# VectorE takes over the first LayerNorm's inverse roots, and gelu goes back to PSUM, in a graph and expert layer kernel

## Chip, core and metric
One core of one Trainium2 chip. The metric is the device time of one execution in microseconds; of several runs the median is told, and one further execution was profiled.

## What is computed
12500 nodes with 256 features each, 200000 edges sorted by destination. First x = x + relu((agg + f) @ W), where f = layernorm(x) and agg[n] is the sum of f[src] over the edges that end in n. Then x = x + ffn(layernorm(x)): a router picks two of eight experts for every node, and the layer adds the weighted outputs.

```python
def _layernorm(x, axis=-1, eps=1e-05):
    m = jnp.mean(x, axis=axis, keepdims=True)
    v = jnp.var(x, axis=axis, keepdims=True)
    return (x - m) / jnp.sqrt(v + eps)
...
agg = jax.ops.segment_sum(feat[src], dst, num_segments=N_NODES)
h = jax.nn.relu((agg + feat) @ weight1)
...
for e in range(E):
    h = jax.nn.gelu(tokens @ w1[e] + b1[e], approximate=False)
    y = h @ w2[e] + b2[e]
    out = out + combine[:, e:e + 1] * y
```

## The kernel before
The nodes are padded to 98 tiles of 128 rows. The work has three stages.

**First LayerNorm (batches).** 14 batches of 7 tiles, four buffers. Every engine walks the batches with `over_batches`: the first four batches written out, a loop of two rounds of four, and two more. SyncE loads x (L248); it waits until the features of the batch four back are made (L247). VectorE's `moments` (L413) takes the statistics of each of the 7 tiles (bn_stats L419, then bn_aggr L426). GpSimd's `ln_scales` (L359) makes the inverse root of the variance for the batch's 7 columns, with `inverse_sqrt` (L218 to L235): three starting steps (L224 to L226) and three Newton rounds of four steps (L228, L229, L233, L234), and two steps for the shift (L370, L372). Each step waits for the one before. ScalarE's `features` (L908) applies scale and shift (L913, 7 times) and copies the result to float16 as the high part (L928); VectorE's `low` (L429) makes the low part by a subtraction (L432), two batches behind `moments`; ScalarE stores both as rows of a table in HBM (L918). On VectorE a batch is `moments(b)`, then `low(b - 2)`. Tile t of a batch holds rows t*128 to t*128+127. When the batches are done, VectorE sets some buffers (L441 to L455) and does the last two `low`, then the setup of the edge counts (L460 to L478).

**Gathers and units.** GpSimd waits for the whole table and then gathers rows by the edges' sources, one indirect DMA of 128 rows each (L381): four make a group of 512 edges, eight groups (slots) an iteration, 49 iterations, 1568 gathers. It waits for a slot to be free (L389) and for its indices (L378). TensorE adds a group to its tile of nodes by matmuls with a one-hot matrix (L756), which VectorE makes (L490) from the destinations; a finished tile is summed by VectorE (L521) and stored. Between the groups of an iteration TensorE, ScalarE and VectorE do the eight parts of a unit, which is the graph product, the second LayerNorm and the experts for two finished tiles. Part u does on TensorE `hidden` for expert u (L785) into the PSUM tensor `ps_h[e & 1]` and `output` of the expert before (L801). ScalarE applies gelu (L953, two of 128x256) from `ps_h` into the SBUF tensor `gel`, and copies that to `hid_hi` (L958, fp32r). VectorE's `hid_low` (L590) subtracts: `hid_lo = gel - hid_hi` (L593). TensorE's `output` waits for `hid_lo` (L794). The other operations of VectorE in a unit are, among others, adding the output (L609), adding a node's own rows (L625), `tok_lo` (L680, the subtraction of L593 for the tokens, with its first input in PSUM) and `base` (L685).

```python
                for t in range(LN_TILES):
                    ins = v.bn_stats(stats[:, 6 * t:6 * t + 6], ln_x[k][:, t * D:(t + 1) * D])
...
                v.wait_ge(hid_hi_ready, m * EXPERTS + e + 1)
                v.tensor_tensor(hid_lo[:, at], gel[:, at], hid_hi[:, at].bitcast(F32),
                                ALU.subtract).then_inc(hid_lo_ready, 1)
```

**Tail.** After the last gather TensorE finishes the last tile, one whole unit and the rest of one.

An engine does its instructions in the order in which they are written; nothing reorders them.

Of the kernel before, what the change touches and what calls it, by code (L numbers as in the profile page):

```python
# [35 lines left out]
P = 128  # L36
# [13 lines left out]
D2, P2 = 2 * D, 2 * P  # L50
# [9 lines left out]
FAR = 1 << 20  # L60
SETUP_STEPS = 13
NEWTON = 3
SQRT_STEPS, LN_SQRT_STEPS = 3 + 3 * NEWTON, 3 + 4 * NEWTON
ROUTE_STEPS, FRONT_STEPS = 7, 3 + SQRT_STEPS


def build(nc, x, src, dst, group_max, gw, router_t, w1, b1, w2, b2, out):
# [7 lines left out]
    with ExitStack() as stack:  # L75
# [6 lines left out]
        def sem(name):  # L82
# [47 lines left out]

        rows = arena[:, 0:SLOTS * CHUNKS * D].bitcast(F16)
        at = SLOTS * CHUNKS * D
        gel = arena[:, at:at + 2 * D2]
        agg = arena[:, at + 2 * D2:at + 3 * D2]
        normed = arena[:, at + 3 * D2:at + 4 * D2]
        staged = arena[:, at + 4 * D2:at + 5 * D2]
        at += 5 * D2
        raw_w1, raw_w2 = arena[:, at:at + WCOLS], arena[:, at + WCOLS:at + 2 * WCOLS]
        assert at + 2 * WCOLS <= 3 * B * LN

# [5 lines left out]

        x_in = [sem(f"ln_x_loaded_{k}") for k in range(LN_BUFFERS)]
        t_out = [sem(f"table_stored_{k}") for k in range(LN_BUFFERS)]
        stats_ready, feat_ready, hi_ready, lo_ready = (sem(n) for n in (
            "ln_scale_ready", "ln_feature_ready", "ln_hi_ready", "ln_lo_ready"))  # L150
        ln_step, moments_ready, ln_scale_step = (sem(n) for n in (
            "ln_vector_step", "ln_moments_ready", "ln_scale_step"))
        consts, weights_in, iotas = sem("small_inputs_loaded"), sem("expert_weights_loaded"), sem("iotas_ready")
# [66 lines left out]
        def inverse_sqrt(engine, wait, y, var, half, work, sem, at, scale=1.0, steps=None):  # L220

            start = (lambda: engine.tensor_scalar(half, var, EPS, -0.5 / scale ** 2, ALU.add, ALU.mult),  # L224
                     lambda: engine.tensor_scalar(y, var, EPS, 1 / scale ** 2, ALU.add, ALU.mult),
                     lambda: engine.tensor_scalar(y.bitcast(I32), y.bitcast(I32), -0.5, float(0x5F3759DF),  # L226
                                                  ALU.mult, ALU.add))
            newton = (lambda: engine.tensor_tensor(work, y, y, ALU.mult),  # L228
                      lambda: engine.tensor_tensor(work, work, half, ALU.mult))  # L229
            if engine is nc.vector:  # L230
                newton += (lambda: engine.scalar_tensor_tensor(y, work, 1.5, y, ALU.add, ALU.mult),)
            else:
                newton += (lambda: engine.tensor_scalar(work, work, 1.5, None, ALU.add),  # L233
                           lambda: engine.tensor_tensor(y, work, y, ALU.mult))  # L234
            for k in steps or range(len(start + NEWTON * newton)):  # L235
                (start + NEWTON * newton)[k]().then_inc(sem, 1)
                wait(sem, at + k + 1)
# [1 line left out]

        @block.sync  # L240
        def _(sp):
            xb = x.rearrange("(b t p) d -> b p t d", p=P, t=LN_TILES)

            def load_x(i, k):
                if not first(i):
# [94 lines left out]
        @block.gpsimd  # L340
        def _(pool):
            pool.iota(node_row[:, :], [[1, P]], base=0, channel_multiplier=0,
                      allow_small_or_imprecise_dtypes=True).then_inc(iotas, 1)
            pool.iota(part_col[:, :], [[0, 1]], base=0, channel_multiplier=1,
                      allow_small_or_imprecise_dtypes=True).then_inc(iotas, 1)
            pool.iota(tile_base[:, 0:TILES + 1], [[-P, TILES + 1]], base=(TILES - 1) * P,
                      channel_multiplier=0, allow_small_or_imprecise_dtypes=True).then_inc(iotas, 1)
            pool.iota(tile_start[:, :], [[0, 1]], base=(TILES - 1) * P, channel_multiplier=-P,
                      allow_small_or_imprecise_dtypes=True).then_inc(iotas, 1)
            pool.iota(expert_row[:, :], [[1, EXPERTS]], base=0, channel_multiplier=0,  # L350
                      allow_small_or_imprecise_dtypes=True).then_inc(iotas, 1)

            def lone_wait(sem, value):


                pool.wait_ge(sem, value)  # L356
                pool.sem_inc(pool_passed, 1)  # L357

            def ln_scales(i, k):  # L359

                b = i * LN_BUFFERS + k
                c = k * LN_TILES
                moments = ln_mv[:, 2 * c:2 * c + 2 * LN_TILES]
                rstd_k, nmr_k = ln_rstd[:, c:c + LN_TILES], ln_nmr[:, c:c + LN_TILES]
                lone_wait(moments_ready, b + 1)
                if not first(i):
                    lone_wait(feat_ready, (b - LN_BUFFERS + 1) * LN_TILES)
                inverse_sqrt(pool, lone_wait, rstd_k, moments[:, 1::2], ln_half[:, :], ln_work[:, :],
                             ln_scale_step, b * (LN_SQRT_STEPS + 1), FSCALE)
                pool.tensor_scalar(ln_work[:, :], moments[:, 0::2], -1.0, None, ALU.mult).then_inc(ln_scale_step, 1)  # L370
                lone_wait(ln_scale_step, (b + 1) * (LN_SQRT_STEPS + 1))
                pool.tensor_tensor(nmr_k, ln_work[:, :], rstd_k, ALU.mult).then_inc(stats_ready, 1)  # L372

            over_batches(pool, ln_scales)
            wait_table(pool)

            def gather(it, u):
                lone_wait(idx_in[u], (it + 1) * 16)  # L378
                for j in range(CHUNKS):
                    c = u * CHUNKS + j  # L380
                    pool.indirect_dma_start(  # L381
                        rows[:, c * 2 * D:(c + 1) * 2 * D], None, table,
                        bass.IndirectOffsetOnAxis(ap=idx[:, c:c + 1], axis=0)).then_inc(row_in[u], 16)

            for u in range(SLOTS):
                gather(0, u)
            with pool.Fori(1, ITERS) as it:  # L387
                for u in range(SLOTS):
                    pool.wait_ge(slot_free[u], it)  # L389
                    gather(it, u)  # L390
# [3 lines left out]
        def _(v):  # L394
# [15 lines left out]
                v.sem_inc(vector_passed, 1)  # L410


            def moments(i, k):  # L413
                b = i * LN_BUFFERS + k
                if not (first(i) and k == 0):
                    v.wait_ge(moments_ready, b)
                v.wait_ge(x_in[k], i * 16 + 16)
                for t in range(LN_TILES):
                    ins = v.bn_stats(stats[:, 6 * t:6 * t + 6], ln_x[k][:, t * D:(t + 1) * D])  # L419
                ins.then_inc(ln_step, 1)  # L420
                if not first(i):
                    lone_wait(stats_ready, b - LN_BUFFERS + 1)
                lone_wait(ln_step, b + 1)
                at = 2 * k * LN_TILES
                for t in range(LN_TILES):
                    ins = v.bn_aggr(ln_mv[:, at + 2 * t:at + 2 * t + 2], stats[:, 6 * t:6 * t + 6])  # L426
                ins.then_inc(moments_ready, 1)
# [9 lines left out]
                if not (first(i) and k < 2):  # L437
                    low(i * LN_BUFFERS + k - 2, (k - 2) % LN_BUFFERS)

            over_batches(v, ln_batch)  # L440
            own(v.memset(comb[:, :], 0.0))  # L441
            own(v.memset(tok_hi[:, :].bitcast(F32), 0.0))
            own(v.memset(onehot[:, :], 0.0))
# [9 lines left out]
            v.memset(comb_a[:, :], 0.0).then_inc(in_dram, 32)  # L453
            v.memset(comb_b[:, :], 0.0).then_inc(stored, 16)
            v.memset(scratch[:, :], 0.0).then_inc(agg_added, 2)  # L455
            for b in (LN_BATCHES - 2, LN_BATCHES - 1):
                low(b, b % LN_BUFFERS)


# [130 lines left out]
            def hid_low(m, e):  # L590
                at = slice((e & 1) * D2, (e & 1) * D2 + D2)
                v.wait_ge(hid_hi_ready, m * EXPERTS + e + 1)
                v.tensor_tensor(hid_lo[:, at], gel[:, at], hid_hi[:, at].bitcast(F32),  # L593
                                ALU.subtract).then_inc(hid_lo_ready, 1)

            def add_output(m, u):
# [304 lines left out]

        @block.scalar
        def _(act):
            tb = table.rearrange("(b t p) c -> b p t c", p=P, t=LN_TILES)

            def features(i, k):
                b = i * LN_BUFFERS + k
                act.wait_ge(stats_ready, b + 1)  # L908
                if not first(i):
                    act.wait_ge(lo_ready, b - LN_BUFFERS + 1)  # L910
                for t in range(LN_TILES):
                    c = k * LN_TILES + t
                    act.activation(ln_f[k][:, t * D:(t + 1) * D], ln_x[k][:, t * D:(t + 1) * D], ACT.Identity,  # L913
                                   bias=ln_nmr[:, c:c + 1], scale=ln_rstd[:, c:c + 1]).then_inc(feat_ready, 1)
# [27 lines left out]
            def unit(m, has_front=True):  # L942
                for e in range(EXPERTS):
# [6 lines left out]
                        act.wait_ge(tok_t, m + 1)  # L950
                        act.activation(tok_hi[:, :], ps_t[:, :], ACT.Copy).then_inc(tok_hi_ready, 1)
                    for f in range(HALVES):
                        g = act.activation(gel[:, at + f * P2:at + (f + 1) * P2],  # L953
                                           ps_h[e & 1][:, f * P2:(f + 1) * P2], ACT.Gelu,
                                           bias=b1_sb[:, e * HALVES + f:e * HALVES + f + 1])
                    g.then_inc(gel_ready, 1)
                    act.wait_ge(gel_ready, m * EXPERTS + e + 1)
                    act.activation(hid_hi[:, at:at + D2], gel[:, at:at + D2], ACT.Copy).then_inc(hid_hi_ready, 1)  # L958
                    if e == 1:
                        act.wait_ge(lead_ready, m + 1)  # L960
                        act.activation(tanh[:, :], lead[:, :], ACT.Tanh, scale=0.5).then_inc(tanh_ready, 1)
# [54 lines left out]
```

## Time and profile before
| what | value |
|---|---|
| median of 3 runs | 2274.67 us (2274.65 to 2279.56) |
| profiled execution | 2278.89 us, its span 2277.1 us |
| TensorE matmul busy | 1937.4 us (85%) |
| VectorE busy | 1565.3 us (69%) |
| ScalarE busy | 749.0 us (33%) |
| GpSimd busy | 1665.4 us (73%) |
| granted TensorE clock, mean | 0.965 |
| DMA | 304.69 MB, mean 134 GB/s |

All times of the trace count from the start of the span. Engines are PE (TensorE), DVE (VectorE), ACT (ScalarE), POOL (GpSimd) and SP (SyncE). "arena" is one SBUF tensor that holds several buffers, the gathered rows and `gel` among them.

### The profile page before, as it was taken

The numbers are of one execution on the slowest core, as the hardware profiler recorded it, in microseconds if no ns is written. First come the engines' busy times: TensorE is split into PE (matmuls) and PEld (weight loads), VectorE is DVE, ScalarE is ACT, GpSimd is POOL, SyncE is SP. The second block draws the span as 40 slices with busy tenths as digits, with TensorE's granted clock in tenths as the row PEclk, the third lists the DMA queues.
The fourth block names the chain that finished last, engine by engine and source line by source line (L and its number), as shares of the span: only waits on it lengthen the run. The fifth ranks groups of instructions, "written<-read, shape, count | busy, mean of one in ns | idle before, by whom it ended". The sixth has DMA issues, their size and how long they took to land.

```text
span 2277.1 us, 54007 instructions
## 1 busy us (share of the span) xinstructions
PE 1937.4 (85%) x13064; PEld 1607.2 (71%) x13065; DVE 1565.3 (69%) x4014; ACT 749.0 (33%) x1514; POOL 1665.4 (73%) x1815
## 2 busy tenths in 40 slices
PE   0018899999899999999999998998999988998989
PEld 0005777777787787777777777777777777777778
DVE  5537677777677676777676776766766766666666
ACT  4622333333333232333333233333323332333334
POOL 5657777777777777777777777777777777777760
PEclk9999999999999999999999999999999999999999
DMA  6754444444444444444444444444444444444430
GB/s 202 226 178 141 133 135 139 131 134 138 132 133 138 132 133 138 132 133 137 127 140 133 130 134 129 129 131 129 128 132 126 128 132 125 126 129 126 129 106 20
DMA packets 231750, 304.69 MB, mean 134 GB/s; under 512 B 88376, under 2 KB 181056, under 8 KB 231488
## 3 DMA queue, kind: packets, MB, share of 16 engines
q0 software_dynamic: 75264, 205.62, 32.0%
q1 hardware_dynamic: 129584, 70.63, 10.9%
q10 hardware_dynamic: 26640, 26.22, 3.4%
q14 instruction: 253, 2.07, 0.3%
q8 instruction: 9, 0.15, 0.0%
HBM read 263.27 MB, written 39.06 MB: 133 GB/s over the span
## 4 chain that ended last, share of the span: by engine, by line
POOL 70%; issue 24%; PE 2%; DMA 2%; POOLq 1%; DVE 0%; ACT 0%; SPq 0%; DVEq 0%; ACTq 0%
POOL arena L381 67%; POOL ln_rstd L234 1%; POOLq L357 1%; POOL ln_work L233 1%; DMA arena<-feature_table,idx 1%; DMA idx<-in_src 1%; PE ps_y_odd L801 1%; PE ps_h_odd L785 0%; PE ps_h_even L785 0%; PE ps_y_even L801 0%; POOL ln_work L228 0%; POOL ln_work L229 0%; DMA arena<-in_x 0%; POOLq L387 0%; POOLq L356 0%
## 5 line engine op out<-in xcount | busy, mean ns | idle before, releaser
L381 POOL DMA_INDIRECT arena<-feature_table,idx x1568 | 1592.6, 1016 | 490.0 <-issue 477.2
L756 PE MATMUL sums<-arena,onehot 128*128 128x512 f16 x1960 | 527.3, 399 | 184.5 <-DVE onehot L490 108.5
L490 DVE SCALAR_TENSOR_TENSOR onehot<-node_row,tile_base,dst_f 128x512 f16 x491 | 359.8, 749 | 228.4 <-issue 189.8
L756 PEld LDWEIGHTS sums<-arena,onehot 128*128 x1960 | 187.2, 99 | 387.1 <-issue 266.3
L593 DVE TENSOR_TENSOR hid_lo<-arena,hid_hi 128x512 fp32r<-128x512 f32 x400 | 276.2, 690 | 190.7 <-ACT hid_hi L958 185.9
L953 ACT ACTIVATE arena<-ps_h_odd,b_sb 128x256 f32<-128x256 f32 x400 | 167.8, 472 | 695.5 <-PE ps_h_odd L785 695.5
L953 ACT ACTIVATE arena<-ps_h_even,b_sb 128x256 f32<-128x256 f32 x400 | 168.2, 471 | 523.4 <-PE ps_h_even L785 523.4
L958 ACT ACTIVATE hid_hi<-arena 128x512 fp32r<-128x512 f32 x400 | 252.5, 631 | 12.7
L785 PE MATMUL ps_h_odd<-tok_hi,w_hi 128*128 128x256 f32 x800 | 205.3, 340 | 0.8 <-issue 0.8
L785 PE MATMUL ps_h_even<-tok_hi,w_hi 128*128 128x256 f32 x800 | 193.8, 324 | 10.1 <-issue 8.1
L785 PEld LDWEIGHTS ps_h_even<-tok_hi,w_hi 128*128 128x128 f32 x800 | 133.7, 193 | 64.7 <-issue 48.3
L785 PE MATMUL ps_h_odd<-tok_lo,w_hi 128*128 128x256 f32 x800 | 171.2, 297 | 0.0
L785 PEld LDWEIGHTS ps_h_odd<-tok_hi,w_hi 128*128 128x128 f32 x800 | 144.9, 209 | 35.9 <-issue 21.0
L785 PE MATMUL ps_h_odd<-tok_hi,w_lo 128*128 128x256 f32 x800 | 170.2, 296 | 0.0
L801 PE MATMUL ps_y_even<-w_hi,hid_hi 128*128 128x256 f32 x800 | 164.1, 287 | 0.6 <-DVE hid_lo L593 0.3
L785 PE MATMUL ps_h_even<-tok_lo,w_hi 128*128 128x256 f32 x800 | 162.8, 285 | 0.0
L785 PE MATMUL ps_h_even<-tok_hi,w_lo 128*128 128x256 f32 x800 | 162.3, 285 | 0.0
L801 PE MATMUL ps_y_odd<-w_hi,hid_hi 128*128 128x256 f32 x804 | 161.0, 281 | 0.9 <-DVE hid_lo L593 0.9
L801 PE MATMUL ps_y_even<-w_lo,hid_hi 128*128 128x256 f32 x800 | 161.0, 283 | 0.0
L801 PE MATMUL ps_y_even<-w_hi,hid_lo 128*128 128x256 f32 x800 | 160.8, 283 | 0.0
L801 PE MATMUL ps_y_odd<-w_hi,hid_lo 128*128 128x256 f32 x804 | 160.0, 280 | 0.0
L801 PE MATMUL ps_y_odd<-w_lo,hid_hi 128*128 128x256 f32 x804 | 159.9, 280 | 0.0
(125 smaller groups left out, 3081.7 us busy)
## 6 DMA issues: line engine op xcount, KB each, us to landing
arena<-feature_table,idx POOLq DMA_INDIRECT x1568
out<-acc_out ACTq DMA_DIRECT2D x51, 256.0 KB, 2.8
arena<-in_x SPq DMA_DIRECT2D x14, 896.0 KB, 5.2
feature_table<-arena ACTq DMA_DIRECT2D x14, 896.0 KB, 4.1
edge_sums<-arena SPq DMA_DIRECT2D x98, 128.0 KB
self_rows<-feature_table SPq DMA_DIRECT2D x49, 256.0 KB
arena<-edge_sums SPq DMA_DIRECT2D x49, 256.0 KB
x<-in_x SPq DMA_DIRECT2D x49, 256.0 KB
```

Of the source, the lines that this page charges most:

```text
L233: newton += (lambda: engine.tensor_scalar(work, work, 1.5, None, ALU.add), lambda: engine.tensor_tensor(y, work, y, ALU.mult))
L234: lambda: engine.tensor_tensor(y, work, y, ALU.mult))
L357: pool.sem_inc(pool_passed, 1)
L381: pool.indirect_dma_start(rows[:, c * 2 * D:(c + 1) * 2 * D], None, table, bass.IndirectOffsetOnAxis(ap=idx[:, c:c + 1], axis=0)).then_inc ...
L490: v.scalar_tensor_tensor(onehot[:, bass.ds(at, CHUNKS * P)].rearrange("p (c n) -> p c n", n=P), node_row[:, :].unsqueeze(1).to_broadcast([ ...
L593: v.tensor_tensor(hid_lo[:, at], gel[:, at], hid_hi[:, at].bitcast(F32), ALU.subtract).then_inc(hid_lo_ready, 1)
L756: mm = pe.matmul(sums[:, bass.ds(b, 2 * D)], onehot[:, bass.ds(a + j * P, P)], rows[:, c * 2 * D:(c + 1) * 2 * D], start=(first and j == 0 ...
L785: mm = pe.matmul(ps_h[e & 1][:, f * P2:(f + 1) * P2], w[:, wcol(e, k, f):wcol(e, k, f) + P], t[:, k * P2:(k + 1) * P2], start=(n == 0), st ...
L801: mm = pe.matmul(ps_y[e & 1][:, h * D:(h + 1) * D], t[:, at:at + P], w[:, wcol(e, k):wcol(e, k) + D], start=(n == 0), stop=(n == 3 * HALVE ...
L953: g = act.activation(gel[:, at + f * P2:at + (f + 1) * P2], ps_h[e & 1][:, f * P2:(f + 1) * P2], ACT.Gelu, bias=b1_sb[:, e * HALVES + f:e ...
L958: act.activation(hid_hi[:, at:at + D2], gel[:, at:at + D2], ACT.Copy).then_inc(hid_hi_ready, 1)
```

## The change
The inverse roots of the first LayerNorm move from GpSimd to VectorE. They are 12 steps (Newton rounds of three) and one for the shift, 13 in place of GpSimd's 17, and are written out between the bn_stats of the next batch: after the bn_stats of tile t come steps 2t and 2t+1. The last batch's steps stand alone. VectorE's buffer settings move ahead of the batches. x and the table are laid out so that a partition holds seven neighbouring rows, `(b p t)` in place of `(b t p)`, on the load and on the store. Gelu is written to its own place in `ps_h`, and the copy to `hid_hi` and the subtraction read it there; `gel` is gone, and the buffers behind it move down in the arena.

```diff
-SQRT_STEPS, LN_SQRT_STEPS = 3 + 3 * NEWTON, 3 + 4 * NEWTON
+SQRT_STEPS = 3 + 3 * NEWTON
+LN_STEPS = SQRT_STEPS + 1
...
-        gel = arena[:, at:at + 2 * D2]
...
-            if engine is nc.vector:
-                newton += (lambda: engine.scalar_tensor_tensor(y, work, 1.5, y, ALU.add, ALU.mult),)
-            else:
-                newton += (lambda: engine.tensor_scalar(work, work, 1.5, None, ALU.add),
-                           lambda: engine.tensor_tensor(y, work, y, ALU.mult))
+            newton += (lambda: engine.scalar_tensor_tensor(y, work, 1.5, y, ALU.add, ALU.mult),)
...
-            xb = x.rearrange("(b t p) d -> b p t d", p=P, t=LN_TILES)
+            xb = x.rearrange("(b p t) d -> b p t d", p=P, t=LN_TILES)
...
-            def ln_scales(i, k):
...
-            over_batches(pool, ln_scales)
...
+            def scale_step(b, k, s):
+                c = k * LN_TILES
+                moments = ln_mv[:, 2 * c:2 * c + 2 * LN_TILES]
+                rstd_k, nmr_k = ln_rstd[:, c:c + LN_TILES], ln_nmr[:, c:c + LN_TILES]
+                at = b * LN_STEPS
+                if s == 0:
+                    lone_wait(moments_ready, b + 1)
+                if not (isinstance(b, int) and b == s == 0):
+                    v.wait_ge(ln_scale_step, at + s)
+                if s < SQRT_STEPS:
+                    inverse_sqrt(v, lambda *_: None, rstd_k, moments[:, 1::2], ln_half[:, :], ln_work[:, :],
+                                 ln_scale_step, 0, FSCALE, steps=(s,))
+                else:
+                    v.scalar_tensor_tensor(nmr_k, moments[:, 0::2], -1.0, rstd_k, ALU.mult, ALU.mult).then_inc(
+                        ln_scale_step, 1)
...
                 for t in range(LN_TILES):
                     ins = v.bn_stats(stats[:, 6 * t:6 * t + 6], ln_x[k][:, t * D:(t + 1) * D])
+                    if not (first(i) and k == 0):
+                        if t == 0 and (not first(i)):
+                            lone_wait(feat_ready, (b - LN_BUFFERS) * LN_TILES)
+                        for s in (2 * t, 2 * t + 1):
+                            if s < LN_STEPS:
+                                scale_step(b - 1, (k - 1) % LN_BUFFERS, s)
...
-            over_batches(v, ln_batch)
             own(v.memset(comb[:, :], 0.0))
...
             v.memset(scratch[:, :], 0.0).then_inc(agg_added, 2)
-            for b in (LN_BATCHES - 2, LN_BATCHES - 1):
+            over_batches(v, ln_batch)
+            last = LN_BATCHES - 1
+            lone_wait(feat_ready, (last - LN_BUFFERS + 1) * LN_TILES)
+            for s in range(LN_STEPS):
+                scale_step(last, last % LN_BUFFERS, s)
+            for b in (last - 1, last):
                 low(b, b % LN_BUFFERS)
...
-                v.tensor_tensor(hid_lo[:, at], gel[:, at], hid_hi[:, at].bitcast(F32),
+                v.tensor_tensor(hid_lo[:, at], ps_h[e & 1][:, :], hid_hi[:, at].bitcast(F32),
                                 ALU.subtract).then_inc(hid_lo_ready, 1)
...
-            tb = table.rearrange("(b t p) c -> b p t c", p=P, t=LN_TILES)
+            tb = table.rearrange("(b p t) c -> b p t c", p=P, t=LN_TILES)
...
-                        g = act.activation(gel[:, at + f * P2:at + (f + 1) * P2],
+                        g = act.activation(ps_h[e & 1][:, f * P2:(f + 1) * P2],
                                            ps_h[e & 1][:, f * P2:(f + 1) * P2], ACT.Gelu,
...
-                    act.activation(hid_hi[:, at:at + D2], gel[:, at:at + D2], ACT.Copy).then_inc(hid_hi_ready, 1)
+                    act.activation(hid_hi[:, at:at + D2], ps_h[e & 1][:, :], ACT.Copy).then_inc(hid_hi_ready, 1)
```

## Rows read from the trace of the kernel before
**Rows 1.** The page: the chain that ended last, and the gathers' group of instructions

```profile
POOL 70%; issue 24%; PE 2%; DMA 2%; POOLq 1%; DVE 0%; ACT 0%; SPq 0%; DVEq 0%; ACTq 0%
...
L381 POOL DMA_INDIRECT arena<-feature_table,idx x1568 | 1592.6, 1016 | 490.0 <-issue 477.2
```

**Rows 2.** L381 by stretch: from:to, length, busy us (count), clock, DMA share, GB/s

```profile
144.20:169.20 25.00, 18.89 (x20) 1.00 0.78 216
200.00:2218.00 2018.00, 1544.77 (x1523) 0.96 0.46 131
```

**Rows 3.** Timeline, gathers and VectorE: start us, length us, engine, line

```profile
207.46 0.68 DVE L593 TENSOR_TENSOR hid_lo<-arena,hid_hi 128x512 fp32r<-128x512 f32 x1
207.58 1.37 POOL L381 DMA_INDIRECT arena<-feature_table,idx  x1 [0.30 <-issue]
...
2204.94 1.10 POOL L381 DMA_INDIRECT arena<-feature_table,idx  x1 [0.30 <-issue]
...
275.25 0.95 POOL L381 DMA_INDIRECT arena<-feature_table,idx  x1 [0.30 <-issue]
275.36 0.69 DVE L680 TENSOR_TENSOR tok_lo<-ps_t,tok_hi 128x512 fp32r<-128x512 f32 x1 [0.44 <-ACT tok_hi L951]
...
2172.83 0.95 POOL L381 DMA_INDIRECT arena<-feature_table,idx  x1 [0.30 <-issue]
```

**Rows 4.** VectorE's groups of instructions, 200 to 2277 us: busy us, mean ns

```profile
L490 DVE SCALAR_TENSOR_TENSOR onehot<-node_row,tile_base,dst_f 128x512 f16 x475 | 348.2, 749 | 224.1 <-issue 189.1 <-PE sums L756 22.7
L593 DVE TENSOR_TENSOR hid_lo<-arena,hid_hi 128x512 fp32r<-128x512 f32 x399 | 275.5, 690 | 190.2 <-ACT hid_hi L958 185.4 <-DVE rstd L231 1.0
```

**Rows 5.** TensorE's waits, 200 to 2230 us: total us, times, longest us

```profile
PE sums L756 <- DVE onehot L490: 93.8, 49, 2.7
PE sums L756 <- DMA arena<-feature_table,idx: 44.3, 38, 2.3
```

**Rows 6.** ScalarE's groups of instructions, 140 to 2277 us

```profile
L958 ACT ACTIVATE hid_hi<-arena 128x512 fp32r<-128x512 f32 x400 | 252.5, 631 | 12.7
L953 ACT ACTIVATE arena<-ps_h_even,b_sb 128x256 f32<-128x256 f32 x400 | 168.2, 471 | 523.4 <-PE ps_h_even L785 523.4
...
L951 ACT ACTIVATE tok_hi<-ps_t 128x512 fp32r<-128x512 f32 x49 | 29.4, 599 | 163.7 <-PE ps_h_odd L785 163.7
```

**Rows 7.** Timeline, start and end of the LayerNorm stage, first gather

```profile
16.02 3.55 ACT L913 ACTIVATE arena<-arena,ln_nmr,ln_rstd 128x256 f32<-128x256 f32 x7 [13.80 <-POOL ln_nmr L372]
...
131.34 2.02 DVE L432 TENSOR_TENSOR arena<-arena 128x1792 f16<-128x1792 f32 x1 [6.30 <-ACT arena L928]
...
138.48 1.41 POOL L381 DMA_INDIRECT arena<-feature_table,idx  x1 [12.54 <-DMA feature_table<-arena]
```

**Rows 8.** Timeline, inside the LayerNorm stage

```profile
63.98 1.78 POOL L234 TENSOR_TENSOR ln_rstd<-ln_work,ln_rstd 128x7 f32<-128x7 f32 x1 [0.18 <-POOL ln_work L233]
...
70.21 1.70 ACT L928 ACTIVATE arena<-arena 128x1792 f16<-128x1792 f32 x1
...
71.94 2.02 DVE L432 TENSOR_TENSOR arena<-arena 128x1792 f16<-128x1792 f32 x1 [3.22 <-ACT arena L928]
...
76.42 0.58 DVE L426 BATCH_NORM_AGGREGATE ln_mv<-stats 128x2 f32<-128x6 f32 x7 [0.15 <-DVE stats L419]
```

**Rows 9.** Timeline, two dependent steps of a unit's own inverse root on VectorE

```profile
2198.37 0.16 DVE L228 TENSOR_TENSOR work<-rstd 128x2 f32<-128x2 f32 x1
2198.57 0.16 DVE L229 TENSOR_TENSOR work<-work,half 128x2 f32<-128x2 f32 x1
```

**Rows 10.** Timeline, VectorE: first statistics; first and last buffer setting

```profile
6.03 2.38 DVE L419 BATCH_NORM_STATS2 stats<-arena 128x6 f32<-128x256 f32 x7 [4.64 <-DMA arena<-in_x]
...
116.67 0.07 DVE L441 MEMSET comb<- 128x16 f32 x1
...
122.15 0.06 DVE L455 MEMSET scratch<- 128x1 f32 x1
```

**Rows 11.** Timeline, VectorE behind the end of an iteration

```profile
1042.24 0.69 DVE L521 TENSOR_REDUCE arena<-sums  x1 [3.91 <-issue]
```

More of the change, by code:

```diff
@@ L132, in build @@
         at = SLOTS * CHUNKS * D
-        gel = arena[:, at:at + 2 * D2]
[L134 to L137, printed above, removed]
+        agg = arena[:, at:at + D2]
+        normed = arena[:, at + D2:at + 2 * D2]
+        staged = arena[:, at + 2 * D2:at + 3 * D2]
+        at += 3 * D2
         raw_w1, raw_w2 = arena[:, at:at + WCOLS], arena[:, at + WCOLS:at + 2 * WCOLS]
@@ L148, in build @@
         t_out = [sem(f"table_stored_{k}") for k in range(LN_BUFFERS)]
-        stats_ready, feat_ready, hi_ready, lo_ready = (sem(n) for n in (
-            "ln_scale_ready", "ln_feature_ready", "ln_hi_ready", "ln_lo_ready"))
+        feat_ready, hi_ready, lo_ready = (sem(n) for n in (
+            "ln_feature_ready", "ln_hi_ready", "ln_lo_ready"))
         ln_step, moments_ready, ln_scale_step = (sem(n) for n in (
@@ L357, in lone_wait @@
                 pool.sem_inc(pool_passed, 1)
-            def ln_scales(i, k):
[L361 to L372, printed above, removed]
-            over_batches(pool, ln_scales)
             wait_table(pool)
@@ L419, in moments @@
                     ins = v.bn_stats(stats[:, 6 * t:6 * t + 6], ln_x[k][:, t * D:(t + 1) * D])
+                    if not (first(i) and k == 0):
[4 more added lines that the diff above has]
+                                scale_step(b - 1, (k - 1) % LN_BUFFERS, s)
                 ins.then_inc(ln_step, 1)
                 if not first(i):
-                    lone_wait(stats_ready, b - LN_BUFFERS + 1)
+                    lone_wait(ln_scale_step, (b - LN_BUFFERS + 1) * LN_STEPS)
                 lone_wait(ln_step, b + 1)
@@ L903, in _ @@
         def _(act):
-            tb = table.rearrange("(b t p) c -> b p t c", p=P, t=LN_TILES)
+            tb = table.rearrange("(b p t) c -> b p t c", p=P, t=LN_TILES)
             def features(i, k):
                 b = i * LN_BUFFERS + k
-                act.wait_ge(stats_ready, b + 1)
+                act.wait_ge(ln_scale_step, (b + 1) * LN_STEPS)
                 if not first(i):
```

## Prediction
> **What bounds the kernel now.** I read the page first [rows 1]. The chain that ended last lies on GpSimd for 70% and on "issue" for 24%, and nearly all of both is one line, L381, the indirect gather: 1568 gathers, 1592.6 us busy, and of the 490.0 us of idle time before them 477.2 us are "issue", GpSimd's own 0.30 us ahead of each gather. It hardly ever waits for a free slot. So from the first gather at 138.48 us [rows 7] to the last at about 2217 us the time is the sum of the gathers, 1568 x 1.33 = 2080 us. Ahead of that lies the first LayerNorm, behind it a tail of some 59 us of TensorE work, which the change leaves alone.
>
> Then I asked whether a gather always costs the same, by the busy time of L381 in two stretches [rows 2]. Between 144.2 and 169.2 us, while VectorE does almost nothing, 20 gathers take 18.89 us, 945 ns each. From 200 to 2218 us 1523 gathers take 1544.77 us, 1014 ns each. The difference, 70 ns x 1523 = 106 us, is paid to something that happens beside them.
>
> The timeline says to what [rows 3]. The gather at 207.58 takes 1.37 us; L593 (hid_lo) has run on VectorE since 207.46 and ends at 208.14. The gather ends at 208.95, some 0.82 us after L593: it had stood still until then, from about 0.125 us after its own start (0.125 + 0.82 is the undisturbed 0.945). I laid all gathers beside VectorE's operations: an L593 covers that instant in 240 gathers, and 183 of them (first and last in [rows 3]) are longer by what was left of L593, 49.7 us together. The rest of the 106 us is found in the same way behind L490 (about 48 us), L625 and L685 (about 10 us): these four read two inputs from SBUF. Beside them [rows 3] have L680 (tok_lo), which has L593's form exactly (128x512, fp32r out, subtract) but takes its first input from PSUM: it covers that instant in 31 gathers (first and last shown), and none of them takes over 949 ns.
>
> Here the Trainium skill ("SBUF — State Buffer", section "SBUF: two separate sides") states a mechanism: VectorE and GpSimd share one pair of SBUF ports, and an operation with two SBUF inputs locks out a GpSimd operation that reads SBUF until it ends. This trace agrees for 183 of 240 crossings and not for the other 57: by the rule alone all 240 would have stalled, 84 us by what was left of each L593, and 84 would stand where 50 stands in (1). The measurement decides.
>
> **The change part by part.**
>
> (1) L593 reads gelu from PSUM. It takes the form of L680, so its stalls go: **-50 us** of gathers. As a lower bound L593's share of the busy time of the two largest kinds [rows 4] is 275.5/(275.5+348.2) = 44%, of 106 us 47 us. Part comes back: L490 now covers the instant in 251 of 491 cases, 51%, partly because a stall by L593 sets the gathers' rhythm; spread evenly it would cover 0.75/1.25 = 60%, so 48 x 60/51 - 48 = 8 us more. That leaves -42 us for GpSimd (-34 to -50). VectorE's own time for L593 stays: both forms take 0.69 us [rows 3].
>
> Against this the Trainium skill ("VectorE: DVE Perf Modes", section on the TRN2 errata) has 62 cycles more for a PSUM source, some 65 ns, 26 us of VectorE time over 400 operations, an estimate from that page; by it the loop of (2) would be 0.065 x 48 = 3 us longer. The 0.68 to 0.69 us of both forms here speak against it.
>
> (2) Can the others follow? Each iteration is 32 gathers, 42.4 us; TensorE takes the rows as they land. In 200 to 2230 us it waits 44.3 us for gathered rows (38 waits) and 93.8 us for L490 [rows 5]. The second is the loop through TensorE, ScalarE and VectorE and doesn't shrink when rows come sooner; the first is all that it can give back. 44.3 us over 48 iterations is 0.92 us each, against 0.87 us (42/48) that GpSimd gains: the two are level, and the eight slots hold a whole iteration of lead. Some of the waits for rows only turn into waits for L490, so I take 36 us of the 42. Ends: 0 and 45.
>
> (3) Gelu is written to PSUM, and its copy hid_hi is read from there. ScalarE's copy of 128x512 takes 599 ns from PSUM (L951) and 631 ns from SBUF (L958) [rows 6], so the copy gets 0.03 us shorter. No row shows a write of ScalarE to PSUM; the gelu itself takes 0.47 us [rows 6], and the slowest other ScalarE operation of that width, L913, 3.55/7 = 0.51 us [rows 7]. I take no change, with -0.03 and +0.04 us as ends. The chain gelu, copy, L593 lies beside the 24 matmuls of TensorE's next part; only in the last part of a unit is it on the loop of (2), where the ends would be 3 x 0.04 x 48 = 6 us at most. Without that cover D below would hold. No wait is added: a part's matmuls into the same PSUM bank already come after the wait for the hid_lo that reads it.
>
> (4) The LayerNorm stage. GpSimd's chain is its bound: ScalarE starts the first batch at 16.02 us, VectorE the last subtraction (L432, of 14) at 131.34, the gathers at 138.48 [rows 7]. From 71.94 to 131.34 seven batches pass, 8.49 us each [rows 7, 8]. In it GpSimd does 17 dependent steps, 15 for the root and two for the shift, and one of them is held up to 1.78 us while L432 runs, the stall of above again; (8.49 - 1.78)/16 gives 0.42 us for each other step with its wait. VectorE does 2.38 [rows 10] + 0.15 + 0.58 + 2.02 = 5.1 us per batch [rows 8], the rest is idle. It now takes 13 steps as well. Its steps of the same kind, dependent on each other, follow each other at 0.20 us [rows 9], 13 x 0.20 = 2.6 us: 7.8 us per batch with 0.1 us for lone waits, and VectorE is the bound. (Between two steps often lies a bn_stats, which could hide some: 7.2 us as lower end; if bn_stats lose their overlap, 0.5 us more: 8.3.) ScalarE needs 3.6 + 1.7 us [rows 7, 8] and stays beneath.
> Start: the memsets, 116.67 to 122.2 us now [rows 10], move ahead of the first batch: from the end of VectorE's first three settings at 1.4 us, 1.4 + 5.5 = 6.9 us, 0.9 us after x lands at 6.03. First batch 3.1 us, second with the first's scales 5.0: ScalarE starts at 15.1. Batch 2's scales end at 28.6, ten periods of 7.84 later batch 12's at 107.0. Then 0.8 + 2.1 us, the last scales alone (2.6) at 112.5, ScalarE 5.3 us more: L432 at 117.8 instead of 131.34, **-13.5 us**. VectorE passes the batch loop's ends while it has no slack now; at the big loop's end it once idles 3.91 us for "issue" [rows 11], so three such ends cost 0 to 6 us: I take 1.5. Part (4): **-12 us**, ends -20 and -3.
>
> (5) The DMAs of this stage move the same 14 x 896 KB each way, with 7 rows in a run per partition instead of separate rows. No row has that form. Only the first load, which lands at 6.03 us [rows 10] while VectorE is now busy until 6.9, and the last store, at its landing 138.48 at the latest [rows 7], are on the path, so 0, with -2 and +3 us as ends. The seven-row order is the same for x and for the table, so gathers find their rows where they did.
>
> **Sum.** The profiled execution took 2278.89 us, its span 2277.1. -12 - 36 = -48: 2230.9 us for it. The median of the runs, 2274.67, is 4.2 us lower, so the forecast is 2226.7, rounded **2227 us**.
>
> **The rivals.**
> A. TensorE's loop is the second bound and gives nothing back: the gathers are faster, then wait for slots, and only (4) remains: 2275 - 12 = 2263. For it: the 93.8 us of waits for L490, twice those for rows. Against it: the 44.3 us for rows in 38 places of 48 iterations [rows 5].
> B. The change doesn't do what it says: the stall isn't bound to the SBUF input. Also 2263. Against it stand 31 gathers under L680.
> C. VectorE's steps cost more than 0.20 us. At 0.25 us the stage is as long as before, and (1) alone gives 2275 - 36 = 2239.
> D. Slower: a gelu written to PSUM takes longer. The page "ScalarE: Activation LUTs" of the Trainium skill says the opposite, that PSUM is the quicker destination. VectorE is in order and waits for hid_hi, 185.4 us ahead of 399 L593 [rows 4], in about half of them, so four parts of an iteration carry two gelus each: 8 x 0.2 us = 1.6 us, less the 0.92 us of slack, 0.7 x 48 = +33 us, less 12: 2296. It turns into a loss from about 0.15 us per gelu; the upper end of (3) is 0.04.
>
> **Numbers.** Forecast 0.62, A 0.14, B 0.06, C 0.10, D 0.08. The range reaches from all terms at their good ends (2275 - 20 - 45 = 2210, and 3 us for a shorter copy and store) to A and B: 2207 to 2264. 0.3% is 6.8 us, about what a measurement here can tell from no change. A, B and C lie below that; a little of D and of the bad ends is within. Faster 0.90, within 0.04, slower 0.06.
>
> **What would show it.** L381 between 200 us and the end falls from 1014 to about 985 ns; gathers crossed by L593 take 0.95 us; GpSimd starts at about 126 us; L432 every 7.8 us; TensorE's waits for rows fall from 44 to under 15 us; L593 still 0.69 us, gelus 0.47. The prediction is wrong if "issue" before L381 turns into waits for slots, if gelus grow by over 0.1 us, or if VectorE's period in the first stage is over 8.4 us.

## The result, and the profile after
The changed kernel takes 2203.01 us (median of 4 runs, 2201.15 to 2205.51) against 2275.68 us before (4 runs). The ratio is 0.9679, 95% interval 0.9664 to 0.9693: 72.7 us less, where 48 were forecast, and 4 us below the lower end of the range. The profiled execution has a span of 2199.3 us against 2277.1.

The page after, the line of the whole, the chain and the gathers' group, which answers to [rows 1] (L381 is L361 now):

```profile
PE 1916.7 (87%) x13064; PEld 1597.6 (73%) x13065; DVE 1580.0 (72%) x4196; ACT 723.4 (33%) x1514; POOL 1545.3 (70%) x1577
...
POOL 68%; issue 24%; DVE 3%; PE 2%; POOLq 1%; ACT 1%; DMA 1%; DVEq 0%; SPq 0%; ACTq 0%
...
L361 POOL DMA_INDIRECT arena<-feature_table,idx x1568 | 1544.4, 985 | 584.9 <-issue 477.5
```

The gathers still set the time: "issue" before them is unchanged at 477.5 us, and the rest of the idle time is the wait for the table at the start. What changed is a gather's mean, 1016 to 985 ns, which is 48.2 us of busy time.

The timeline, which answers to [rows 7] (L913 is L921, L432 is L436):

```profile
14.08 0.60 ACT L921 ACTIVATE arena<-arena,ln_nmr,ln_rstd 128x256 f32<-128x256 f32 x1 [11.87 <-DVE ln_nmr L408]
...
102.36 2.02 DVE L436 TENSOR_TENSOR arena<-arena 128x1792 f16<-128x1792 f32 x1 [3.20 <-ACT arena L936]
...
108.96 1.10 POOL L361 DMA_INDIRECT arena<-feature_table,idx  x1 [107.44 <-DMA feature_table<-arena]
```

So the whole difference of the spans is told by two stretches. The first gather starts at 108.96 us instead of 138.48, 29.5 us earlier. From its start to the last one's end it is 2021.9 us instead of 2070.1, 48.2 us less. Behind the last gather 68.5 us remain, before and after. 29.5 + 48.2 = 77.7 of the 77.8 us. Of the 29.5 us, 27.0 lie between ScalarE's first operation and the start of VectorE's last (115.3 us before, 88.3 after), 1.9 ahead of them and 0.5 behind. The move of VectorE's settings was not run alone; before, the last L432 waits 6.30 us for ScalarE behind them [rows 7], so they were off the path at that end. (Here the prediction had the last gather at about 2217 us and a tail of 59 us; the trace of before has 2208.5 and 68.5. Nothing hung on it, nor on 1568 x 1.33, which is 2085 and not 2080.)

The medians are only 72.7 us apart: the profiled execution lay 3.2 us above its median before, and 1.9 us below it after. A second profiled execution of the changed kernel (span 2207.8 us, run `changed_again` below) has its first gather at 108.95 us as well, but gathers of 991 ns, 39.3 us less than before where the first has 48.2. So the share of the first stage is firm, and that of the gathers is known to some 9 us.

The same subtraction beside the gathers, timeline after; L593 is L601. It answers to the upper part of [rows 3], first and last of 220 gathers over which an L601 lies 0.125 us after their start:

```profile
167.73 0.69 DVE L601 TENSOR_TENSOR hid_lo<-ps_h_even,hid_hi 128x512 fp32r<-128x512 f32 x1 [0.56 <-ACT hid_hi L966]
168.04 0.95 POOL L361 DMA_INDIRECT arena<-feature_table,idx  x1 [0.30 <-issue]
...
2128.08 0.69 DVE L601 TENSOR_TENSOR hid_lo<-ps_h_odd,hid_hi 128x512 fp32r<-128x512 f32 x1 [1.79 <-ACT hid_hi L966]
2128.40 0.95 POOL L361 DMA_INDIRECT arena<-feature_table,idx  x1 [0.30 <-issue]
```

None of the 220 takes over 0.95 us. The subtraction itself is as long as it was. What is left above 945 ns a gather is 62.7 us in all (110.8 before): 49 us behind the one-hot (L498), nearly all of the rest behind the other operations with two SBUF inputs.

### The profile page after: what moved, and what is told of

Read it like the earlier page. It is cut to its first block, busy times and chain, and to the rows that moved or that the text cites. A ratio compares the mean times of both kernels' runs of the same rounds, so it can differ in the third digit from the quotient of the medians.

```text
span 2199.3 us, 53689 instructions
## 1 busy us (share of the span) xinstructions
PE 1916.7 (87%) x13064; PEld 1597.6 (73%) x13065; DVE 1580.0 (72%) x4196; ACT 723.4 (33%) x1514; POOL 1545.3 (70%) x1577
## 4 chain that ended last, share of the span: by engine, by line
POOL 68%; issue 24%; DVE 3%; PE 2%; POOLq 1%; ACT 1%; DMA 1%; DVEq 0%; SPq 0%; ACTq 0%
POOL arena L361 68%; DVE stats L417 1%; POOLq L353 1%; PE ps_y_odd L809 1%; PE ps_h_odd L793 0%; PE ps_h_even L793 0%; ACT arena L921 0%; PE ps_y_even L809 0%; DVE ln_mv L430 0%; DVE ln_work L229 0%; DVE ln_work L228 0%; DVE ln_rstd L230 0%; POOLq L367 0%; DMA feature_table<-arena 0%; DMA arena<-edge_sums 0%
## 5 line engine op out<-in xcount | busy, mean ns | idle before, releaser
L361 POOL DMA_INDIRECT arena<-feature_table,idx x1568 | 1544.4, 985 | 584.9 <-issue 477.5
L764 PE MATMUL sums<-arena,onehot 128*128 128x512 f16 x1960 | 519.5, 396 | 159.2 <-DVE onehot L498 104.4
L498 DVE SCALAR_TENSOR_TENSOR onehot<-node_row,tile_base,dst_f 128x512 f16 x491 | 359.8, 749 | 225.1 <-issue 199.2
L961 ACT ACTIVATE ps_h_odd<-ps_h_odd,b_sb 128x256 f32<-128x256 f32 x400 | 161.8, 444 | 695.1 <-PE ps_h_odd L793 685.0
L961 ACT ACTIVATE ps_h_even<-ps_h_even,b_sb 128x256 f32<-128x256 f32 x400 | 162.2, 444 | 497.7 <-PE ps_h_even L793 497.7
L601 DVE TENSOR_TENSOR hid_lo<-ps_h_odd,hid_hi 128x512 fp32r<-128x512 f32 x200 | 138.1, 690 | 120.4 <-ACT hid_hi L966 117.9
L601 DVE TENSOR_TENSOR hid_lo<-ps_h_even,hid_hi 128x512 fp32r<-128x512 f32 x200 | 136.8, 684 | 44.7 <-ACT hid_hi L966 43.4
```

The source lines that it names most:

```text
L361: pool.indirect_dma_start(rows[:, c * 2 * D:(c + 1) * 2 * D], None, table, bass.IndirectOffsetOnAxis(ap=idx[:, c:c + 1], axis=0)).then_inc ...
L498: v.scalar_tensor_tensor(onehot[:, bass.ds(at, CHUNKS * P)].rearrange("p (c n) -> p c n", n=P), node_row[:, :].unsqueeze(1).to_broadcast([ ...
L601: v.tensor_tensor(hid_lo[:, at], ps_h[e & 1][:, :], hid_hi[:, at].bitcast(F32), ALU.subtract).then_inc(hid_lo_ready, 1)
L764: mm = pe.matmul(sums[:, bass.ds(b, 2 * D)], onehot[:, bass.ds(a + j * P, P)], rows[:, c * 2 * D:(c + 1) * 2 * D], start=(first and j == 0 ...
L961: g = act.activation(ps_h[e & 1][:, f * P2:(f + 1) * P2], ps_h[e & 1][:, f * P2:(f + 1) * P2], ACT.Gelu, bias=b1_sb[:, e * HALVES + f:e * ...
```

## The experiments

**The two halves alone.** First gelu in PSUM alone, in the kernel before:

```diff
-    act.activation(gel[:, at + f * P2:at + (f + 1) * P2], ps_h[e & 1][...], ACT.Gelu, ...)
+    act.activation(ps_h[e & 1][:, f * P2:(f + 1) * P2], ps_h[e & 1][...], ACT.Gelu, ...)
-    v.tensor_tensor(hid_lo[:, at], gel[:, at], hid_hi[:, at].bitcast(F32),
+    v.tensor_tensor(hid_lo[:, at], ps_h[e & 1][:, :], hid_hi[:, at].bitcast(F32),
```

> The kernel before with gelu in PSUM and nothing else. Theory (the gathers gain their whole stall time, and TensorE follows because its clock falls less often): 2275.7 - 48 = 2228, within 4 us; L381 at 985 ns, first gather still at 138.5 us, granted TensorE clock over 0.968. Rival (part of the 48 us was the shorter start's doing): over 2235.

Measured 2234.96 us against 2278.64 of before in the same call, ratio 0.9805 (0.9789 to 0.9822): 43.7 us less. The level is 7 us above the expected one, 3 of them because before was 3 us higher in that call; the difference is 4 us short of 48. So the expected 2228 within 4 us was missed, and the rival's "over 2235" was missed by 0.04 us; the time alone doesn't decide between them. The trace has the first gather at 138.37 us and the gathers 44.1 us shorter, L381 at 988 ns. That lies between the two executions of the changed kernel (39.3 and 48.2 us), so no part of the gain is seen to hang on the shorter start. Then the changed kernel with gelu back in SBUF:

```diff
-    v.tensor_tensor(hid_lo[:, at], ps_h[e & 1][:, :], hid_hi[:, at].bitcast(F32),
+    v.tensor_tensor(hid_lo[:, at], gel[:, at], hid_hi[:, at].bitcast(F32),
```

> The changed kernel with gelu back in SBUF. Theory (the two parts add): first gather at 109 us, gathers still 1016 ns, 2275.7 - 29.5 = 2246, within 4 us. Rival (the parts help each other): 2251 or more.

2247.3 us, ratio 0.9855 (0.9837 to 0.9874), first gather at 109.00 us, L362 at 1015 ns. The theory holds, with a difference of 31.3 us to before in the same call. The ratios multiply to 0.9805 x 0.9855 = 0.9663, and the changed kernel has 0.9679: the parts add within the intervals, neither is seen to help the other.

**The layout.** The changed kernel with both rearrangements as before:

```diff
-            xb = x.rearrange("(b p t) d -> b p t d", p=P, t=LN_TILES)
+            xb = x.rearrange("(b t p) d -> b p t d", p=P, t=LN_TILES)
```

> The changed kernel with a partition's rows 128 apart again, for x and for the table. Theory A (VectorE bounds the LayerNorm stage, layout is off the path): first gather at 109 to 110 us, total 2203 to 2205, batches at 6.6 us. Theory B (the DMAs would be the bound at 1 KB rows): batches at over 7 us, first gather at 113 us or later, total over 2207.

2203.09 us, ratio 0.9662 (0.9646 to 0.9678), beside the changed kernel's 2203.01 in another call. Batches stay at 6.6 us, the first gather starts at 109.49. The DMAs do have more work with it. The stretch 20 to 80 us (length, busy us of PE, PEld, DVE, ACT and POOL with their counts, granted clock, DMA share, GB/s), old layout:

```profile
20.00:80.00 60.00, 0.00 (x0) 0.00 (x0) 57.37 (x253) 47.84 (x74) 0.00 (x0) 1.00 0.88 278
```

and the changed kernel:

```profile
20.00:80.00 60.00, 0.00 (x0) 0.00 (x0) 57.36 (x253) 47.85 (x74) 0.00 (x0) 1.00 0.77 283
```

Nearly the same bytes a second cost 0.88 of the DMA engines' time with rows apart and 0.77 with rows together. VectorE, 57.4 of 60 us busy in both, is the bound, so the layout is worth nothing measurable here.

**Where the steps stand.** The changed kernel with the 13 steps behind the seven bn_stats:

```diff
-                        for s in (2 * t, 2 * t + 1):
-                            if s < LN_STEPS:
-                                scale_step(b - 1, (k - 1) % LN_BUFFERS, s)
                 ins.then_inc(ln_step, 1)
+                if not (first(i) and k == 0):
+                    for s in range(LN_STEPS):
+                        scale_step(b - 1, (k - 1) % LN_BUFFERS, s)
```

> The changed kernel with the 13 steps of a batch behind its seven bn_stats instead of between them. Theory (a step costs 0.20 us when it waits for the one before, and less between bn_stats): batches at 5.13 + 13 x 0.20 + 0.1 = 7.8 us instead of 6.6, twelve of them, first gather at 109 + 14 = 123 us, total about 2216. Rival (the place of the steps doesn't matter, I only mis-sized the rest): under 2206.

2212.86 us, ratio 0.9711 (0.9695 to 0.9727), 9.8 us over the changed kernel. The first gather starts at 119.32 us, 10.4 us later; a batch takes 7.44 us, mean of eleven. The expected 7.8, 123 and 2216 us were each too high, but the place of the steps does matter. Its timeline:

```profile
39.84 0.15 DVE L224 TENSOR_SCALAR ln_half<-ln_mv 128x7 f32<-128x7 f32 x1
40.02 0.17 DVE L225 TENSOR_SCALAR ln_rstd<-ln_mv 128x7 f32<-128x7 f32 x1
...
40.43 0.17 DVE L228 TENSOR_TENSOR ln_work<-ln_rstd 128x7 f32<-128x7 f32 x1
40.63 0.17 DVE L229 TENSOR_TENSOR ln_work<-ln_work,ln_half 128x7 f32<-128x7 f32 x1
40.83 0.17 DVE L230 SCALAR_TENSOR_TENSOR ln_rstd<-ln_work,ln_rstd 128x7 f32<-128x7 f32 x1
```

and the changed kernel's:

```profile
34.73 0.42 DVE L417 BATCH_NORM_STATS2 stats<-arena 128x6 f32<-128x256 f32 x1
35.07 0.15 DVE L224 TENSOR_SCALAR ln_half<-ln_mv 128x7 f32<-128x7 f32 x1
35.25 0.17 DVE L225 TENSOR_SCALAR ln_rstd<-ln_mv 128x7 f32<-128x7 f32 x1
35.33 0.42 DVE L417 BATCH_NORM_STATS2 stats<-arena 128x6 f32<-128x256 f32 x1
```

Read the starts, not the lengths. In a row the steps start 0.20 us apart, as [rows 9] had said. Between bn_stats a pair of steps puts the next bn_stats 0.60 us behind the last instead of 0.33 (the seven in a row of the block form, whose 2.38 us overlap a little): 0.28 us for two steps, not 0.40. The second step starts 0.18 us after the first, but the next bn_stats, which waits for nothing, starts 0.08 us after the second while that is still running.

**What stalls a gather.** One more subtraction ahead of every hid_lo in the changed kernel, once with both inputs in SBUF, once with its first in PSUM:

```diff
+                v.wait_ge(spare_written, m * EXPERTS + e + 1)
+                v.tensor_tensor(spare[:, :], w1_hi[:, 0:D2].bitcast(F32), w2_hi[:, 0:D2].bitcast(F32),
+                                ALU.subtract).then_inc(spare_written, 1)
```

> The changed kernel and, ahead of every hid_lo subtraction, one more of the same size with both inputs in SBUF and its result thrown away. Theory (two SBUF inputs stall a gather): the gathers' time over 945 ns each rises from 62 us by about 50 us, L361 to about 1015 ns. Rival (the stall hung on something of gel, such as its place beside the gathered rows): 62 us stays. The added 400 x 0.6 us on VectorE may also make TensorE wait and so the total rise by more than the stalls.

> The same extra subtraction, with its first input in PSUM: the same work for VectorE. Theory: the gathers' time over 945 ns stays at 62 us, within 8 us, and L361 at 985 ns. Rival (any long VectorE operation stalls a gather): as in extra_two_sbuf. The difference of the two totals is what the stalls are worth with VectorE's load held equal, 40 to 50 us if the gathers still bound both.

2229.69 us, ratio 0.9791 (0.9774 to 0.9807), with two SBUF inputs; 2219.53 us, ratio 0.9741 (0.9724 to 0.9758), with one in PSUM. A gather under the first of each, timelines with two SBUF inputs:

```profile
173.01 0.69 DVE L605 TENSOR_TENSOR spare<-w_hi 128x512 fp32r<-128x512 f32 x1
173.11 1.41 POOL L363 DMA_INDIRECT arena<-feature_table,idx  x1 [0.30 <-issue]
```

and with one in PSUM:

```profile
168.39 0.69 DVE L605 TENSOR_TENSOR spare<-ps_h_even,w_hi 128x512 fp32r<-128x512 f32 x1
168.59 0.95 POOL L363 DMA_INDIRECT arena<-feature_table,idx  x1 [0.30 <-issue]
```

Laid against all gathers, the spare operation with two SBUF inputs stalls 156 of the 198 it covers, by 42.4 us; the one with a PSUM input none of 220. That settles which property matters: the place of the inputs, not the length of the operation and not gel's own place. But both expected sums were missed. The gathers' time over 945 ns went from 62.7 only to 85.9 us (two in SBUF), and to 77.5 (one in PSUM) where it was to stay. The reason is the one-hot, which has two SBUF inputs in all of them: its own stalls are 49 us in the changed kernel, 34 in the first and 67 in the second. How often the one-hot meets the start of a gather depends on everything around it, so stalls of one operation can be counted but those of two don't add. The totals differ by 10 us, not by the expected 40 to 50, with stalls that differ by 8.4, for the same reason.

**How fast the rest can go.** The changed kernel with two gathers per group instead of four:

```diff
-                for j in range(CHUNKS):
+                for j in range(CHUNKS // 2):
...
-                    c = u * CHUNKS + j
+                    c = u * CHUNKS + j % (CHUNKS // 2)
                     mm = pe.matmul(
```

> The changed kernel with two gathers per group in place of four; the matmuls of the third and fourth chunk take the rows of the first and second, so each edge sum is of other rows. GpSimd has half its work, and what is left is the loop of TensorE, ScalarE and VectorE alone. Theory (that loop is nearly as long as the gathers, which are 41.3 us an iteration in the changed kernel): 40 to 41 us an iteration, total 2140 to 2190. Rival (the loop had ample room, the waits for rows understate it): under 2100.

2144.87 us, ratio 0.942 (0.9402 to 0.9439). GpSimd's waits, who waited for what, us in total, times, longest:

```profile
POOL arena L361 <- PE sums L764: 998.3, 367, 6.2
POOL arena L361 <- issue: 133.6, 406, 2.0
```

The theory holds. Now the gathers wait for slots and TensorE never for rows. An iteration takes 40.1 us (mean of 44), against 41.2 in the changed kernel and 42.2 before. That is 2.1 us under an iteration of the kernel before, where I had read 0.92 us of room from TensorE's waits for rows, and 1.1 us under one of the changed kernel. The run is one of the changed kernel with half the rows moved, so 2.1 us is an estimate for the loop as it was before.

**The next stall.** The one-hot in four operations, each with one tensor input in SBUF and two pointer scalars:

```diff
-                v.scalar_tensor_tensor(onehot[...], node_row[:, :].unsqueeze(1).to_broadcast([P, CHUNKS, P]),
-                    tile_base[:, bass.ds(i, 1)], dst_f[...].to_broadcast([P, CHUNKS, P]), ALU.add, ALU.is_equal)
+                for c in range(CHUNKS):
+                    ins = v.tensor_scalar(onehot[:, bass.ds(at + c * P, P)], node_row[:, :],
+                                          tile_base[:, bass.ds(i, 1)], dst_f[:, bass.ds(group * CHUNKS + c, 1)],
+                                          ALU.add, ALU.is_equal)
```

> The changed kernel with the one-hot matrix made by four tensor_scalar of 128x128 with two pointer scalars, one SBUF tensor input each, in place of one operation of 128x512 with two. Theory (its 48.7 us of stalls go, TensorE's loop gives back what it can): the gathers' time over 945 ns falls to about 14 us, L361 to 955 ns, total 2203 minus 10 to 45 us. Rival (float16 operations lock GpSimd out in another way, or four instructions cost VectorE so much more that TensorE waits): L361 stays at 985 ns, or total 2200 or more.

2187.92 us, ratio 0.9614 (0.958 to 0.9648), L361 at 961 ns. The gathers' time over 945 ns is 25.5 us, where about 14 were expected: some 20 of them lie behind L633 (a node's own rows), L693 (`base`) and L511 (the low parts of the weights), which still have two SBUF inputs. Because its single times lay between 2181 and 2198 us, it was run again in more rounds beside the changed kernel:

> The changed kernel itself, beside the next run on the same chip. Both theories: 2203 us, within 3.

> The one-hot in four operations again, in more rounds: the first run's single times spread from 2181 to 2198. Theory (its gain over the changed kernel is real, 15 us, and limited by TensorE's loop): median 2183 to 2192, below every run of the changed kernel. Rival (within the spread): over 2198.

2206.08 us (2203.29 to 2211.51, ratio 0.9677, 0.9654 to 0.97) and 2186.42 us (2181.31 to 2192.03, ratio 0.9591, 0.9567 to 0.9616). The changed kernel is 3 us over what was expected of it, as is the kernel before in that call (2280.03 us). The one-hot in four operations beats both kernels, by 20 us the changed one. Its page and its waits in the second run:

```profile
L361 POOL DMA_INDIRECT arena<-feature_table,idx x1568 | 1510.9, 964 | 594.9 <-issue 457.7
```

```profile
POOL arena L361 <- PE sums L764: 27.4, 79, 1.6
```

The gathers' busy time is 42 us under that of the changed kernel in the same call (1553.3), 33 us under its first execution, but now GpSimd waits for slots: the loop has become a second bound, as rival A had it for the change itself.

## Why the prediction missed, point by point
Two terms of the sum were too small: the LayerNorm stage (-12, measured -29.5) and what TensorE gives back (-36, measured -48.2 and -39.3 in two executions). Neither alone would have left the range.

**L593 reads gelu from PSUM, its stalls go: right**, by the traces and by the spare operations. Its 49.7 us are gone in every kernel with gelu in PSUM, and stay in the one with gelu in SBUF (roots alone, L362 at 1015 ns).

**The stalls that come back elsewhere, 8 us: the size isn't settled, its reasoning is doubtful.** In five executions with gelu in PSUM (the changed kernel twice, gelu alone, the old layout, the steps in a block) the gathers are 48.2, 39.3, 44.1, 44.2 and 48.6 us shorter than before, so of 50 us between 1 and 10 came back, and -42 (-34 to -50) held. But "spread evenly it would cover 60%" doesn't price it. In the first trace of the changed kernel the one-hot did cover the instant in 60% of its cases (294 of 491, from 251), yet its stalls went only from 48 to 49 us: 202 gathers stalled behind it in place of 174, each by 0.24 us in place of 0.27. In the second they are 54 us. The spare runs show 34 and 67 us, so the term wanted a wide range.

**TensorE gives back 36 of 42: mis-sized**, and the first of the two sizes that put the forecast too high (the second is the LayerNorm stage). The step that failed is "the first is all that it can give back", with the 6 us taken off for it: all that the gathers gained, 48.2 us in one execution and 39.3 in the other, went out of the total. TensorE's waits over 200 to 2131 us, kernel before:

```profile
PE sums L756 <- DVE onehot L490: 89.4, 47, 2.6
PE sums L756 <- DMA arena<-feature_table,idx: 40.3, 35, 2.3
```

and changed:

```profile
PE sums L764 <- DVE onehot L498: 91.4, 47, 2.6
PE sums L764 <- DMA arena<-feature_table,idx: 24.4, 20, 2.3
```

Only 16 us of the waits for rows went while the gathers gained 48; yet no gather waited for a slot. The work between the waits became shorter too. ScalarE's two gelus and its copy took 0.03 us less each, and TensorE's mean granted clock rose from 0.965 to 0.973, with 158 us at the lower of its two levels before and 120 after; half of the 38 us is 19 us of TensorE work. But the second profile of the changed kernel has 0.968 and 140 us. Gelu alone has 140 and the old layout 126 us, the two kernels with gelu in SBUF 158 (before) and 154 (roots alone). So less time at the lower level goes with gelu in PSUM, but whether it is cause or effect of the shorter loop isn't shown. What is shown is that there was room: no gather of the changed kernel waits for a slot, and with the gathers halved an iteration takes 40.1 us.

**ScalarE's operations, 0: nearly.** ScalarE's groups after:

```profile
L961 ACT ACTIVATE ps_h_even<-ps_h_even,b_sb 128x256 f32<-128x256 f32 x400 | 162.2, 444 | 497.7 <-PE ps_h_even L793 497.7
...
L966 ACT ACTIVATE hid_hi<-ps_h_even 128x512 fp32r<-128x512 f32 x200 | 119.6, 598 | 6.4
```

Gelu into PSUM takes 444 ns against 471, the copy 598 against 631 as [rows 6] had promised. Rival D is refuted. The Trainium skill ("ScalarE: Activation LUTs", section "Step-by-step: what each stage is for") has PSUM as the quicker destination for ScalarE; the trace agrees, by 27 ns. The estimate of 65 ns more for a PSUM source, from the Trainium skill ("VectorE: DVE Perf Modes", section "The TRN2 errata"), isn't seen, and the measurement decides: L601 takes 684 and 690 ns, L593 took 690.

**The LayerNorm stage, -12: right in kind, mis-sized by more than half.** It measured -29.5. VectorE is the bound, as forecast, and the first gather wasn't at 126 but at 109 us. Five pieces make up the 17.5 us. The step that failed is "13 x 0.20 us = 2.6 us" a batch: between bn_stats the steps cost 0.14 us each, and I had kept that hiding for the lower end: 10.4 us, shown by the block form. A batch of the block form is 7.44 us against my 7.84, because I had added lengths (2.38, 0.58, 2.02) of operations of which each starts some 0.1 us before the one ahead ends: 0.4 x 11 = 4.4 us. The ends of the batch loop cost 0.17 us once and not 1.5. The rest is 1.0 us at the start (ScalarE at 14.08 us, not 15.1) and 0.5 us from the last subtraction to the first gather (6.60 us, 7.14 before). The memsets ahead were as expected. (Rival C's sum was off here: 0.05 us more for each of 13 steps is 0.65 us a batch, some 8 us over the stage, so about 4 of the 12 us would have stayed, and 2235 is what it gives, not 2239.)

**The rule of the ports: I applied it wrongly.** I held that by the Trainium skill all 240 crossings should have stalled, and 57 didn't. The Trainium skill ("SBUF — State Buffer", section "SBUF: two separate sides") also says that whichever of the two starts first gets the pair. Every L593 that stalled a gather had started at least 47 ns before it. Of the 57 others 54 had started 30 ns before the gather or later, or had under 20 ns left. So the trace agrees with the rule for a gather that starts second, but for three crossings; my instant, 0.125 us into the gather, was a little late for deciding who comes first. By the same rule an L593 that starts second would be held until the gather ends, and that the trace doesn't show: 265 of them started while a gather ran and took 672 to 707 ns, as long as the rest. The measurement decides: of the two only the gather pays. The 49.7 us had been counted, so the sum is untouched.

The range failed at its lower end: it took -20 for the stage, for which the 7.2 us per batch that I named would have given no more, while the batch was 6.6. A bound from a batch without any cost for the second of two steps, 5.1 + 7 x 0.20 = 6.5 us, would have held the result. The medians came out 5 us nearer to the forecast than the two profiled executions; that is chance.

## What to carry to other kernels
Where GpSimd issues gathers and is the bound, look for VectorE operations with two SBUF inputs beside them, and move one input to PSUM or make it a pointer scalar: the first costs VectorE nothing here, the second 0.27 us for each one-hot (491.5 us busy in place of 359.8, over 491 of them), and both give GpSimd back what was left of each operation at the gather's start. Price short VectorE steps by the distance of starts, and price them where they will stand: a step that waits for the one before it costs less with an independent operation in between. TensorE's waits for an input were here less than what it could give back; one run with half the producer's work showed more. And stalls that shift with the rhythm of a loop want more than one profiled execution: the same kernel gave 39 and 48 us.

## What was not expected of the hardware
With two SBUF inputs in the spare operation 156 of 198 crossings stalled, with one in PSUM 0 of 220. A gather never stalled when the operation started after it (none of 39 under L593, none of 30 under the spare operation), and VectorE was never held by a running gather (265 L593 at 672 to 707 ns). The stalls of an operation that wasn't touched, the one-hot, moved between 34 and 67 us with the rhythm around it. The same LayerNorm traffic cost 0.88 of the DMA engines' time in runs of 1 KB and 0.77 with a partition's seven rows in one run, at 278 and 283 GB/s.
